# Macaron block with a compressive memory: the memory read as one product of 130 columns, the key projection in two column halves

### What does this kernel compute?

```python
x = x + 0.5 * ffn(layernorm(x))        # 128 -> 384 (silu(gate) * up) -> 128, int weights / 127
x = x + attn(layernorm(x))
x = x + 0.5 * ffn(layernorm(x))

# attn:
q, k, v = x @ Wq, x @ Wk, x @ Wv       # 128, 64 and 64 columns
a_dot = softmax(q4 @ k4.T * 8**-0.5) @ v4
sigma_q = elu(q.reshape(B, S, 2, 64))
a_mem = (sigma_q @ memory) / (sigma_q @ memory_norm)[..., None]
w = sigmoid(memory_weight)
out = a_dot * (1 - w) + a_mem * w
```

### What was edited?

The 64 x 64 memory stands twice on the diagonal of a 128 x 128 tile, and the norm stood in a tile of its own with two columns. Now both are one tile of 130 columns, and each of the four token tiles of a chunk is multiplied by it once instead of by two tiles in turn. The results stand 256 columns apart over two PSUM banks, which q and k used in turn before the read as well. The key projection, one product of 64 weight columns and 512 tokens onto partitions 0 to 63, becomes two products of 64 weight columns and 256 tokens each, onto partitions 0 to 63 and 64 to 127; the copies of k out of PSUM (ScalarE), its second part (VectorE) and its spill then have 128 partitions x 256 instead of 64 x 512.

```diff
@@ -79,8 +79,7 @@
         ident = sb("ident", [P, P])
         ident_b = sb("ident_b", [P, P], bf16)
         wq_s, wk_s, wv_s = sb("wq_s", [P, D]), sb("wk_s", [P, KV]), sb("wv_s", [P, KV])
-        mem_s = sb("mem_s", [P, D])
-        norm_s = sb("norm_s", [P, GROUP])
+        mem_s = sb("mem_s", [P, D + GROUP])
         w_int = sb("w_int", [P, 3, HID], i32)
         w_f = sb("w_f", [P, 3, HID])
         mw = sb("mw", [P, 1])
@@ -107,7 +106,7 @@
         xn_hat = sb("xn_hat", [P, TPC, D])
         xn_t = sb("xn_t", [P, CH])
         q_p = sb("q_p", [P, 2, PARTS, CH])
-        k_p = sb("k_p", [KV, 2, PARTS, CH])
+        k_p = sb("k_p", [P, 2, PARTS, CH // 2])
         q_neg, q_exp, q_elu = sb("q_neg", [P, CH]), sb("q_exp", [P, CH]), sb("q_elu", [P, CH])
         r_den = sb("r_den", [P, 2, TPC * GROUP])
         a_mem = sb("a_mem", [P, TPC, D])
@@ -131,7 +130,10 @@
 
         wide = [ctx.enter_context(nc.psum_tensor(f"wide{n}", [P, 1024], f32)) for n in range(2)]
         banks = [wide[n // 2][:, 512 * (n % 2):512 * (n % 2) + 512] for n in range(4)]
-        banks += [bank(f"bank{n}") for n in range(4, 8)]
+        banks += [bank(f"bank{n}") for n in range(4, 6)]
+        read_b = ctx.enter_context(nc.psum_tensor("read_b", [P, 1024], f32))
+        banks += [read_b[:, 0:512], read_b[:, 512:1024]]
+        read_t = read_b[:, :].rearrange("p (m e) -> p m e", m=TPC)
         gate_b, up_b = (banks[0], banks[2]), (banks[1], banks[3])
         tr_b, y_b, q_b, k_b = banks[4], banks[5], banks[6], banks[7]
         t_b, pv_b = banks[4:7], banks[7]
@@ -285,7 +287,8 @@
                 sp.dma_start(q_spill[bass.ds(pair * P, P), :, h * CH:(h + 1) * CH],
                              q_p[:, h, :, :]).then_inc(spilled[h], 16)
                 sp.wait_ge(k2_done, at(2, pair, h + 1))
-                sp.dma_start(k_spill[bass.ds(pair * KV, KV), :, h * CH:(h + 1) * CH],
+                v = k_spill[bass.ds(pair * KV, KV), :, h * CH:(h + 1) * CH]
+                sp.dma_start(bass.AP(v.tensor, v.offset, [[CH // 2, 2], [PARTS * S, KV], [S, PARTS], [1, CH // 2]]),
                              k_p[:, h, :, :]).then_inc(spilled[h], 16)
 
             def phase1(pair, h):
@@ -304,7 +307,7 @@
             sp.wait_ge(zeroed, 1)
             for g in range(GROUP):
                 sp.dma_start(mem_s[KV * g:KV * g + KV, KV * g:KV * g + KV], memory).then_inc(mem_loaded, 16)
-                sp.dma_start(norm_s[KV * g:KV * g + KV, g:g + 1],
+                sp.dma_start(mem_s[KV * g:KV * g + KV, D + g:D + g + 1],
                              memory_norm.rearrange("(n a) -> n a", a=1)).then_inc(mem_loaded, 16)
             load_n(1, 0)
             phase1(0, 0)
@@ -378,8 +381,7 @@
             pool.memset(neg_half[:, :], -0.5)
             pool.memset(neg_one[:, :], -1.0)
             pool.memset(neg_16[:, :, :], -1.0)
-            pool.memset(mem_s[:, :], 0.0)
-            pool.memset(norm_s[:, :], 0.0).then_inc(zeroed, 1)
+            pool.memset(mem_s[:, :], 0.0).then_inc(zeroed, 1)
             pool.memset(ident[:, :], 0.0)
             pool.memset(ident_b[:, :], 0.0).then_inc(ident_set, 1)
             pool.wait_ge(ident_set, 1)
@@ -563,7 +565,7 @@
                 act.wait_ge(q_ps, at(2, pair, h + 1))
                 act.activation(q_p[:, h, 0, :].bitcast(f32r), q_b[:, :], ACT.Copy).then_inc(q1_done, 1)
                 act.wait_ge(k_ps, at(2, pair, h + 1))
-                act.activation(k_p[:, h, 0, :].bitcast(f32r), k_b[0:KV, :], ACT.Copy).then_inc(k1_done, 1)
+                act.activation(k_p[:, h, 0, :].bitcast(f32r), k_b[:, 0:CH // 2], ACT.Copy).then_inc(k1_done, 1)
                 act.wait_ge(v_ps, at(2, pair, h + 1))
                 if isinstance(pair, int) and pair == 0 and h == 0:
                     act.wait_ge(ones_set, 1)
@@ -705,7 +707,7 @@
                 dve.tensor_tensor(q_p[:, h, 1, :].bitcast(f32r), q_b[:, :], q_p[:, h, 0, :], ALU.subtract
                                   ).then_inc(q2_done, 1)
                 dve.wait_ge(k1_done, at(2, pair, h + 1))
-                dve.tensor_tensor(k_p[:, h, 1, :].bitcast(f32r), k_b[0:KV, :], k_p[:, h, 0, :], ALU.subtract
+                dve.tensor_tensor(k_p[:, h, 1, :].bitcast(f32r), k_b[:, 0:CH // 2], k_p[:, h, 0, :], ALU.subtract
                                   ).then_inc(k2_done, 1)
 
             def proj_elu(pair, h):
@@ -717,16 +719,18 @@
             def memory_read(pair, h):
 
                 dve.wait_ge(am_ps, at(2, pair, h + 1))
-                dve.reciprocal(r_den[:, 0, :], k_b[:, 0:TPC * GROUP]).then_inc(am_step, 1)
+                dve.reciprocal(r_den[:, 0, :].rearrange("p (m g) -> p m g", g=GROUP), read_t[:, :, D:D + GROUP]
+                               ).then_inc(am_step, 1)
                 dve.wait_ge(am_step, at(4, pair, 2 * h + 1))
                 dve.tensor_scalar(r_den[:, 1, :], r_den[:, 0, :], w_col, None, ALU.mult).then_inc(am_step, 1)
                 dve.wait_ge(am_step, at(4, pair, 2 * h + 2))
 
                 if isinstance(pair, int) and 2 * pair + h == CHUNKS - 1:
                     dve.wait_ge(xm_done, CHUNKS - 1)
-                dve.tensor_tensor(a_mem[:, :, :].rearrange("p t (g e) -> p (t g) e", g=GROUP),
-                                  q_b[:, :].rearrange("p (n e) -> p n e", e=KV),
-                                  r_den[:, 1, :].unsqueeze(2).broadcast_to([P, TPC * GROUP, KV]),
+                dve.tensor_tensor(a_mem[:, :, :].rearrange("p t (g e) -> p t g e", g=GROUP),
+                                  read_t[:, :, 0:D].rearrange("p t (g e) -> p t g e", g=GROUP),
+                                  r_den[:, 1, :].rearrange("p (t g) -> p t g", g=GROUP).unsqueeze(3)
+                                  .broadcast_to([P, TPC, GROUP, KV]),
                                   ALU.mult).then_inc(am_done, 1)
 
             def mixing_weights():
@@ -894,7 +898,10 @@
                 if later(pair, h, 1):
                     pe.wait_ge(am_done, at(2, pair, h))
                 mm(q_b[:, :], wq_s[:, :], xn_t[:, :], start=True, stop=True).then_inc(q_ps, 1)
-                mm(k_b[0:KV, :], wk_s[:, :], xn_t[:, :], start=True, stop=True).then_inc(k_ps, 1)
+                for c in range(2):
+                    i = mm(k_b[KV * c:KV * c + KV, 0:CH // 2], wk_s[:, :], xn_t[:, CH // 2 * c:CH // 2 * c + CH // 2],
+                           start=True, stop=True)
+                i.then_inc(k_ps, 1)
                 for m in range(TPC):
                     i = mm(tr_b[:, KV * m:KV * m + KV], xn_t[:, P * m:P * m + P], wv_s[:, :], start=True, stop=True)
                 i.then_inc(v_ps, 1)
@@ -904,9 +911,7 @@
                 pe.wait_ge(q2_done, at(2, pair, h + 1))
                 pe.wait_ge(k2_done, at(2, pair, h + 1))
                 for m in range(TPC):
-                    mm(q_b[:, P * m:P * m + P], q_elu[:, P * m:P * m + P], mem_s[:, :], start=True, stop=True)
-                    i = mm(k_b[:, GROUP * m:GROUP * (m + 1)], q_elu[:, P * m:P * m + P], norm_s[:, :],
-                           start=True, stop=True)
+                    i = mm(read_t[:, m, 0:D + GROUP], q_elu[:, P * m:P * m + P], mem_s[:, :], start=True, stop=True)
                 i.then_inc(am_ps, 1)
 
             pe.wait_ge(ident_set, 3)
```

### What did one profiled run look like?

One profiled execution on the slowest core, in us unless ns is written; L12 is line 12 of the kernel. 1 busy time (PEld: TensorE's weight loads), 2 busy tenths in 40 slices (PEclk: granted clock), 3 DMA queues, 4 the chain that ended last, 5 costly groups with the idle time before them and its releaser, 6 DMA issues.

```text
span 874.4 us, 18165 instructions
## 1 busy us (share of the span) xinstructions
PE 853.6 (98%) x7068; PEld 380.3 (43%) x7068; DVE 766.7 (88%) x967; ACT 648.0 (74%) x1251; POOL 245.8 (28%) x562
## 2 busy tenths in 40 slices
PE   6999988999999999999999999999999999999997
PEld 4666644433333333333333333333333333334655
DVE  3777778899999999999999999999999999932775
ACT  3656530588888888888888888888888888887442
POOL 6233221022222222333222222223332233323420
PEclk9999985799999999999999999999999999999999
DMA  3224220000001100000000011100000000000011
GB/s 107 66 81 129 92 98 21 25 28 27 28 27 33 36 31 31 28 26 28 27 27 28 27 34 35 33 30 27 26 28 27 27 27 28 2 3 1 25 36 37
DMA packets 31913, 32.28 MB, mean 37 GB/s; under 512 B 11544, under 2 KB 24664, under 8 KB 31832
## 3 DMA queue, kind: packets, MB, share of 16 engines
q1 hardware_dynamic: 31144, 30.59, 11.5%
q10 hardware_dynamic: 688, 0.59, 0.2%
HBM read 21.73 MB, written 8.39 MB: 34 GB/s over the span
## 4 chain that ended last, share of the span: by engine, by line
PE 95%; DVE 2%; ACT 1%; DMA 0%; POOL 0%; issue 0%; DVEq 0%; ACTq 0%
PE bank L966 38%; PE bank L979 33%; PE wide L871 5%; PE bank L882 5%; PE wide L872 5%; PE wide L931 4%; DVE m_neg L752 1%; PE bank L907 1%; PE bank L896 1%; PE bank L897 1%; PE bank L899 1%; PE bank L860 1%; PE bank L889 1%; DMA x_n<-x 0%; ACT xn_hat L528 0%; PE bank L908 0%
## 5 line engine op out<-in xcount | busy, mean ns | idle before, releaser
L606 ACT ACTIVATE probs<-bank 128x512 f32<-128x512 f32 x1024 | 551.6, 596 | 117.2 <-PE bank L966 66.5
L752 DVE TENSOR_REDUCE m_neg<-wide 128x1 f32<-128x1024 f32 x512 | 611.7, 1216 | 14.4 <-PE wide L931 13.1
L931 PE MATMUL wide<-k_op,q_op 60*128 60x512 f32 x1024 | 386.1, 461 | 5.4 <-DVE m_neg L752 5.4
L966 PE MATMUL bank<-q_op,k_op 64*128 64x512 f32 x1024 | 378.0, 451 | 0.0
L979 PE MATMUL bank<-probs,v 128*32 128x256 f32 x4096 | 321.7, 392 | 0.1
L966 PEld LDWEIGHTS bank<-q_op,k_op 64*128 64x128 f32 x1024 | 156.3, 185 | 214.2 <-ACT probs L606 185.5
L931 PEld LDWEIGHTS wide<-k_op,q_op 60*128 60x128 f32 x1024 | 157.6, 190 | 24.4 <-DVE m_neg L752 21.8
L979 PEld LDWEIGHTS bank<-probs,v 128*32 128x32 f32 x4096 | 84.3, 108 | 171.2 <-ACT probs L606 132.5
L460 POOL TENSOR_TENSOR r_sum<-o_s,neg 128x16 f32<-128x16 f32 x32 | 93.3, 2915 | 23.3 <-DVE o_s L778 23.3
L452 POOL COPY v<-v_all 128x72 f32<-128x72 f32 x32 | 8.0, 250 | 257.1 <-PE bank L979 257.1
L669 DVE SCALAR_TENSOR_TENSOR gated<-th,wide 128x512 f32<-128x512 f32 x48 | 32.6, 680 | 46.0 <-ACT th L554 45.5
(11 more groups left out here) (86 smaller groups left out, 401.0 us busy)
## 6 DMA issues: line engine op xcount, KB each, us to landing
q_op<-q_spill SPq DMA_DIRECT2D x64, 128.0 KB
k_op<-k_spill SPq DMA_DIRECT2D x128, 64.0 KB
q_spill<-q_p SPq DMA_DIRECT2D x8, 512.0 KB, 3.7
q_op<-m_rows SPq DMA_DIRECT2D x248, 4.0 KB
x_n<-x SPq DMA_DIRECT2D x8, 256.0 KB, 2.9
x_r<-x SPq DMA_DIRECT2D x8, 256.0 KB, 3.3
k_spill<-k_p SPq DMA_DIRECT2D x8, 256.0 KB, 4.0
out<-out_c SPq DMA_DIRECT2D x8, 256.0 KB, 2.3
```

The lines of the kernel that those rows point to most:

```text
L606: act.activation(probs[:, i % 2, g, 4 * half:4 * half + 4, :].rearrange("p t s -> p (t s)"), t_b[(4 * i + q) % 3][:, :], ACT.Exp, scale=SM ...
L752: dve.tensor_reduce(m_neg[:, par, g, st:st + 1], wide[g][:, :], AX.X, ALU.max, negate=True).then_inc(a_used, 1)
L931: i = mm(wide[g][:, 512 * half:512 * half + 512], q_op[rows, slot, P * st:P * st + P], k_op[rows, slot, 512 * half:512 * half + 512], star ...
L966: mm(t_b[idx % 3][:, :], k_op[rows, u, P * i:P * i + P], q_op[rows, u, 512 * half:512 * half + 512], start=True, stop=True).then_inc(t_rea ...
```

### What were the times without the change?

| what | value |
|---|---|
| time, median of 3 (lowest to highest) | 874.72 us (873.42 to 876.78) |
| profiled execution, its own time | 876.3 us |
| its span | 874.4 us |
| mean granted TensorE clock | 0.975 |
| TensorE matmul busy | 853.6 us (98%) |
| VectorE busy | 766.7 us (88%) |
| ScalarE busy | 648.0 us (74%) |
| GpSimd busy | 245.8 us (28%) |
| chain that ended last, TensorE's share | 95% |

### Did it help?

New time over old: 0.9925, so faster.

The changed kernel took 868.49 us (median of 6 runs, 866.79 to 869.71) against 875.56 us before (six runs, the three of the table above among them, 873.42 to 877.79). The ratio is 0.9925 with a 95% interval of 0.9905 to 0.9946, so 4.7 to 8.3 us faster.

The account below looks back on a forecast made before the run. TensorE was taken to bound phase 1 and attention. Savings of 3.3 us (read), 3.1 (keys), 1.6 (VectorE's wait) and 1.1 (last keys, k residue) sum to 9.1, giving 865.5 us, between 861 and 869.5.

Parts of the forecast that it names:

- The read: Memory product in phase 1: 0.44 us a token tile falls by 0.22, so four tiles save 0.88 us a chunk.
- the size of the loss: Projection's transpose in phase 1 waits for the normalised tile: only about 0.67 of 0.88 us usable, five bodies, 3.3 us.
- The keys: Key projection: two halves side by side take 0.55 us instead of 1.00, 0.45 saved in seven chunks, 3.1 us.
- Between the stages: VectorE's 1.95 us wait for the last memory product loses about 1.6; last key projection and shorter k residue give 1.1.
- Attention unchanged: Third stage and attention's own work stay unchanged; attention, bound by TensorE, only starts earlier by the 9.1 us.
- The way to a slower time: Attention's start: TensorE at 1.2 GHz some 15 us longer, about 880 us; slower by over 0.5% had chance 0.02.

### Why was the prediction right, and where its sum was off?

The forecast was 865.5 us, 9.1 below the kernel before, in a range of 861 to 869.5; measured were 868.49 us, 7.07 below the kernel before and 1.0 inside the upper end of the range. The main cause is TensorE's own time in the first stage, which it bounds: its work on one chunk (the body) fell from 13.45 to 12.44 us, and the stretch between its second and its last down product from 79.84 to 74.41 us. The two parts do this independently: the memory read as one product alone took 2.90 us off that stretch, the key projection in two halves alone 2.52, both 5.43.

**The read, mechanism right.** The step said that two products of 128 and 2 columns cost 0.44 us a token tile, and one of 130 columns would cost 0.22. It does: four tiles take 0.89 us. The reason was tested: with the norm padded from 2 to 128 columns a tile still took 0.44 us and the stretch 79.85 us. What is saved is a second pair of matmul instructions with its two weight loads of the same tile, not columns. The Trainium skill's page "TensorE: Matmul & The Clock Gate", section "LDWEIGHTS (loading the stationary operand)", says that a load's time goes by the number of weight columns, and its formula gives 107 ns for 128; the trace agrees for 128, with 0.11 us for each of the four instructions of a tile, those of the 2-column product included. No run here varies the weight columns of the read, so that it is the load and not another cost of an instruction is argued and not shown.

**The read, the size of the loss.** The forecast let 0.21 of the 0.88 us of a body go to a wait of the projection's transpose for the normalised tile, leaving 0.67 and 3.3 us in all (its own two times, 84.15 and 84.85, are 0.70 apart). Measured with the one-product read alone: 0.59 us a body, 2.90 us in the stretch, so 0.29 of the 0.88 was lost. The transpose lost only 0.12 us (0.44 to 0.56 in the mean of five bodies), but a second wait had been missed: the hidden block right behind the read needs VectorE's hidden product of two blocks before, which ends at 80.28 us when the block's weights are loaded at 80.33. The run in which ScalarE's four normalisations of a chunk were one instruction shows that 0.19 us of the loss is waiting: the body fell from 12.44 to 12.25 us, by 0.12 at the transpose, which went back to 0.44, and by 0.07 at the block. Where the other 0.1 us goes stays open.

**The keys, right, but six of them.** The step estimated 0.55 us for the two halves from the attention products that run side by side; they took 0.58 instead of 1.00. Put on the same 64 partitions, the two halves took 1.01 us and the kernel 874.76 us, no change; it is the second column group that gives the gain. The Trainium skill's page "TensorEngine Tiling (Array Packing)", section "Key Properties", says that different tiles of the array can load weights and multiply in parallel; the trace agrees with 0.58 against 1.01. The forecast counted seven savings of 0.45, 3.1 us; six projections, at 0.42 each, gave 2.52. The seventh is not on the chain that ended last: behind the last down product that goes over q's copies on ScalarE and VectorE to the moments of the next normalisation. Only the shorter second part of k counts there: from the last down product to the next transpose it was 10.89 us in the changed kernel, 11.15 with the one-product read alone and 11.14 before.

**Between the stages, right by its pieces, the whole stretch open.** 2.7 us were forecast, 1.6 of them from VectorE's 1.95 us wait for the last memory product and 1.1 from the last keys and the shorter second part of k. In the first profile of the changed kernel the last read went from 3.54 to 2.07 us (the wait to 0.48), the last key projection from 1.74 to 0.77 and the way to the transpose from 11.14 to 10.89: 2.69 us. The read's 2.07 stood in a second execution too, and with the key halves alone it was still 3.54. But the last keys took 1.05 us in that second execution, and the stretch fell by only 1.99. A different grant of the clock goes with as much: with only the norm padded, and a granted clock of 1.00 instead of 0.66 from 120 to 130 us, the stretch was 2.13 us shorter than before. So the full agreement of 2.69 with 2.7 is in part luck.

**Attention unchanged, right.** From the second pair on, 689.26 us before and 689.23 after.

**The sum.** The forecast of 9.1 us has 1.0 us too much in phase 1 (6.4 forecast, 5.4 measured): 0.4 from the larger loss behind the read, 0.6 from the seventh projection and from 0.42 in place of 0.45. The other two stretches, the start and the entry into attention, came out 0.45 us longer in one profile of the changed kernel and 0.76 in another. Each of the two differs by more than that between these two executions (2.49 and 2.80 us, in opposite ways), and their sum was 0.75 us shorter than before with only the norm padded. Whether the change has a part in this rest of the gap stays open: by the median times, 7.07 less 5.43 leaves 1.6 us for everything outside the first stage, where 2.7 were forecast.

**The way to a slower time.** It was that TensorE stays at 1.2 GHz some 15 us longer at the start of attention, which would eat the gain. A later rise of the clock does happen: one execution of the changed kernel had a granted clock of 0.70 from 160 to 165 us, another 1.00, and the stretch into attention was 48.90 against 46.10 us. But that was 2.80 us, in an execution that still took 869.52 us, and the kernel before had a late rise too (0.75 from 160 to 165 us, 0.66 from 165 to 170).

### What carries over to other kernels?

Where TensorE sets the pace and products are small, count them by their instructions and weight loads, not by their columns (here 2 columns cost what 128 did): two products that share a stationary tile become one if their moving tiles are laid side by side, and here that halved the read's 1.78 us. Splitting a product of 64 weight columns over its moving columns paid here when the halves went to different column groups; with both on the same partitions nothing was gained. Before booking the whole saving, look at every wait that follows the shortened work in program order, not only at the nearest: here a third of 0.88 us was lost behind the read, 0.19 of it shown as waits at two places, where the forecast had looked at one.

### What did the runs show of the hardware that was not expected?

The granted clock at the start differs between executions of the same kernel: 0.66 from 10 to 20 us in one, 1.00 in another, where the second down product began at 33.09 and at 30.60 us. The later rise in front of attention differed the other way (46.10 and 48.90 us for that stretch). The Trainium skill's page "TensorE: Matmul & The Clock Gate", section "What's actually happening", says that the number of matmuls at the low clock varies from run to run of the same kernel; the two traces agree that it varies, with 0.66 and 1.00 in that stretch.

A key projection of 512 tokens and 64 weight columns took 1.00 us where a q projection of 512 tokens and 128 columns took 0.86, so 0.14 us lie on top of that. The two halves side by side took 0.58, which is 0.15 above half of 0.86. The surcharge is nearly the same in both forms; no run here isolates what it is.
